# Cross-attention block with a mixture of experts on one core: the last batch's row numbers stored first, its gathers and VectorE's statistics reordered

**Profile.** The page is one execution under the profiler, slowest core; times in us unless marked ns, Lnnn a source line. Parts: engine busy times, 40 slices in busy tenths (PEclk is TensorE's granted clock), DMA queues, the critical chain, the costliest instruction groups (busy, mean ns, idle before and its releaser), DMA issues.

```text
span 207.9 us, 2694 instructions
## 1 busy us (share of the span) xinstructions
PE 199.5 (96%) x858; PEld 155.9 (75%) x858; DVE 152.9 (74%) x306; ACT 99.7 (48%) x157; POOL 105.3 (51%) x82
## 2 busy tenths in 40 slices
PE   7989999999999999799999999999999999999991
PEld 3448768687788878568888888888888888888870
DVE  0399999979899664689898999986377292861832
ACT  3699999986964725206063126204591323142100
POOL 2000389585985957776665782404940105458200
PEclk9999999999999999999999999999999999999998
DMA  5999939366774932736999676999591547640106
GB/s 173 382 421 406 423 116 238 119 152 202 152 115 147 200 99 33 118 54 186 305 298 355 138 151 188 309 404 264 145 289 61 224 183 214 168 175 0 54 0 210
DMA packets 19810, 40.88 MB, mean 197 GB/s; under 512 B 3280, under 2 KB 7376, under 8 KB 18768
## 3 DMA queue, kind: packets, MB, share of 16 engines
q1 hardware_dynamic: 16688, 36.20, 52.2%
q0 software_dynamic: 2816, 4.20, 13.4%
q10 hardware_dynamic: 288, 0.26, 0.4%
HBM read 30.16 MB, written 8.40 MB: 186 GB/s over the span
## 4 chain that ended last, share of the span: by engine, by line
PE 54%; DMA 16%; DVE 13%; issue 5%; ACT 5%; POOL 5%; POOLq 0%; SPq 0%
PE bank L1765 31%; PE bank L1779 16%; DMA x_sb<-y_table,ff_row 8%; DMA y_table<-val 4%; DMA wide_raw<-in_W_t 3%; PE bank L1726 3%; DVE top L1295 3%; PE bank L1752 3%; DVE found L1299 3%; DVE hexp L1270 2%; DVE val L1289 2%; POOL x_sb L857 2%; ACT hexp L970 1%; POOL ff_row L845 1%; POOL ring L832 1%
## 5 line engine op out<-in xcount | busy, mean ns | idle before, releaser
L1765 PE MATMUL bank<-acts,ring 128*128 128x512 f32 x288 | 66.8, 390 | 0.0
L1765 PEld LDWEIGHTS bank<-acts,ring 128*128 128x128 f32 x288 | 53.9, 188 | 11.3 <-DVE ring L1250 0.2
L1701 PE MATMUL bank<-wide,acts 128*128 128x512 f32 x192 | 48.0, 405 | 0.2 <-DVE acts L1278 0.2
L832 POOL TENSOR_TENSOR ring<-ring_raw,ring 128x1024 fp32r<-128x1024 f32 x13 | 32.8, 2531 | 26.5 <-ACT ring L963 15.4
L1701 PEld LDWEIGHTS bank<-wide,acts 128*128 128x128 f32 x192 | 35.8, 188 | 11.1 <-issue 3.3
L1779 PE MATMUL bank<-ring,wide 128*128 128x512 f32 x144 | 33.7, 390 | 0.0
L857 POOL DMA_INDIRECT x_sb<-y_table,ff_row x16 | 27.0, 1690 | 10.2 <-DVE found L1299 3.7
L963 ACT CAST ring<-ring_raw 128x1024 fp32r<-128x1024 f32 x24 | 25.0, 1051 | 14.7 <-DMA ring_raw<-in_gate_up_t 7.4
L1779 PEld LDWEIGHTS bank<-ring,wide 128*128 128x128 f32 x144 | 27.0, 188 | 5.6
L1726 PE MATMUL bank<-ring,first_xnT 128*128 128x512 f32 x96 | 23.6, 396 | 0.5 <-DVE first_xnT L1332 0.5
L838 POOL TENSOR_TENSOR acts<-hexp,acts 128x512 fp32r<-128x512 f32 x8 | 10.8, 1439 | 22.2 <-ACT acts L987 22.2
(11 more groups left out here) (88 smaller groups left out, 233.0 us busy)
## 6 DMA issues: line engine op xcount, KB each, us to landing
ring_raw<-in_gate_up_t SPq DMA_DIRECT2D x16, 512.0 KB, 7.1
x_sb<-in_x SPq DMA_DIRECT2D x4, 1024.0 KB, 13.3
ring_raw<-in_down_t SPq DMA_DIRECT2D x8, 512.0 KB, 8.4
y_table<-val SPq DMA_DIRECT2D x16, 256.0 KB, 4.1
out<-x_sb SPq DMA_DIRECT2D x16, 256.0 KB, 4.3
val<-in_x SPq DMA_DIRECT2D x4, 1024.0 KB
acts_raw<-blocks SPq DMA_DIRECT2D x32, 64.0 KB, 2.5
ctxT<-in_ctx_t SPq DMA_DIRECT2D x4, 256.0 KB, 7.0
```

What stands on the lines that cost most here:

```text
L832: nc.gpsimd.tensor_tensor(ring[:, r % RING, LO, :], ring_raw[:, r % RING, LO, :], ring[:, r % RING, HI, :].bitcast(F32), ALU.subtract).the ...
L1701: last = nc.tensor.matmul(bank[Y_BANK[n]][:, :], hT[:, b % 2, c, w, t * P:(t + 1) * P], W1p[:, c, v, :], start=False, stop=(c == KC - 1 an ...
L1765: last = nc.tensor.matmul(bank[(UP_BANK if half else GATE_BANK)[KC * e + c]][:, :], ring[:, r % RING, w, col:col + P], xnT[:, (e - 1) % 2, ...
```

**Starting point.**

- median of 3 runs: 208.3 us (207.94 to 209.2)
- the profiled execution's own time: 209.65 us
- its span: 207.9 us
- granted TensorE clock, mean: 0.997
- TensorE matmul busy: 199.5 us (96%)
- VectorE / ScalarE / GpSimd busy: 152.9 / 99.7 / 105.3 us
- TensorE's waits for VectorE with over 0.4 us: 1.2 us for `xn` (L1324), 0.8 for `hexp` (L1270), 0.5 for `first_xnT` (L1332)

**Task.**

```python
# x (4, 512, 512), ctx (4, 512, 128); 8 heads of 64; 4 experts
def gat_layer(x, adj, W, a_self, a_neigh, b):
    feat = jnp.einsum('nf,hfo->hno', x, W)
    e = attn_self[:, :, None] + attn_neigh[:, None, :]
    e = jax.nn.leaky_relu(e, 0.2) + MASK_VAL * (1.0 - adj)[None, :, :]
    out = jnp.einsum('hnm,hmo->hno', jax.nn.softmax(e, axis=-1), feat) + b[:, None, :]
    return jax.nn.elu(concat_heads(out))
...
x = x + per_graph(ctx_512, _layernorm(x))      # two gat_layers; the normed x is used as adj
x4 = _layernorm(x).reshape(B, G, 4, H)          # token n goes to expert n % 4
gate, up = split(jnp.einsum('bgeh,ehd->bged', x4, gate_up_proj))
out = jnp.einsum('bgei,eih->bgeh', silu(gate) * up, down_proj)
x = x + out.reshape(B, N, H)
```

**Patch.** Three lists are put in another order; no instruction is added or taken away. On the DMA queue the row numbers of batch 3 are stored ahead of its y tile 12 instead of behind it, and VectorE makes them ahead of y tiles 12 to 15, of which 14 and 15 now come ahead of `x2_stats(0, 2)`. On GpSimd `r_low(4)` moves ahead of the first gather of batch 2; the look-ups of expert 3 of batches 0, 1 and 2 move behind the gathers of expert 2, and `gather(0, 2)` with `follow(1, 2)` behind the gathers of experts 0 and 1 of batch 3. On VectorE the statistics of expert 1 move ahead of two steps of expert 0, `r_low(7)` moves back, and `first_inner(2)`, `normalize(1, 2)` and `normalize(1, 3)` move ahead of the statistics of expert 2.

```diff
@@ sync
             store_y(11)
             load_r(8)
+            store_f(3)
             store_y(12)
-            store_f(3)
             store_y(13)
@@ gpsimd
             follow(2, 0)
             x2_inverse(0, 1)
             follow(2, 1)
-            follow(0, 3)
+            r_low(4)
             gather(2, 0)
-            gather(0, 2)
-            follow(1, 2)
-            r_low(4)
-            x2_inverse(0, 2)
             follow(3, 0)
             follow(3, 1)
-            follow(1, 3)
+            x2_inverse(0, 2)
             gather(3, 0)
             gather(3, 1)
             gather(2, 1)
             x2_inverse(0, 3)
+            follow(1, 2)
+            x2_inverse(1, 0)
+            gather(0, 2)
+            x2_inverse(1, 2)
             gather(1, 2)
             follow(2, 2)
-            x2_inverse(1, 0)
-            follow(2, 3)
             follow(3, 2)
-            x2_inverse(1, 2)
             gather(2, 2)
             gather(3, 2)
+            follow(0, 3)
+            follow(1, 3)
+            follow(2, 3)
             x2_inverse(2, 0)
@@ vector
             find_row(3, 3)
+            rows(3)
             y_value(12)
             y_value(13)
-            rows(3)
+            y_value(14)
+            y_value(15)
             x2_stats(0, 2)
-            y_value(14)
             x2_moments(0, 2)
             first_inner(0)
-            y_value(15)
             normalize(0, 2)
             r_low(5)
             r_low(6)
             turned_low(0, 2)
             first_inner_low(0)
             first_inner(1)
-            r_low(7)
             x2_stats(0, 3)
             x2_moments(0, 3)
             x2_stats(1, 0)
             x2_stats(1, 1)
             normalize(0, 3)
+            x2_moments(1, 0)
+            x2_moments(1, 1)
+            x2_stats(1, 2)
+            x2_stats(1, 3)
             first_inner_low(1)
-            x2_moments(1, 0)
-            x2_stats(1, 2)
-            x2_moments(1, 1)
-            x2_stats(1, 3)
             x2_moments(1, 2)
-            turned_low(0, 3)
+            x2_moments(1, 3)
             normalize(1, 0)
             normalize(1, 1)
+            first_inner(2)
+            turned_low(0, 3)
             output(0, 0)
-            x2_moments(1, 3)
+            normalize(1, 2)
+            normalize(1, 3)
+            r_low(7)
             x2_stats(2, 0)
             x2_moments(2, 0)
-            first_inner(2)
-            normalize(1, 2)
-            normalize(1, 3)
             x2_stats(2, 1)
             turned_low(1, 0)
```

**Effect.** The edit cost 5.6% of the run time.

The changed kernel took 220.5 us (median of 6 runs, 219.07 to 221.21) against 208.8 us for the kernel before beside it: a ratio of 1.0561 with a 95% interval of 1.0515 to 1.0607, so 5.6% or some 11.7 us slower. The span of the profiled execution grew from 207.9 to 218.4 us.

A forecast was written before the change was run, and what follows sets the result against it. The prediction took TensorE, busy for 96% of the span, to bound the kernel. It summed 208.3 - 2.7 (entry of batch 3 to the first expert) + 0.5 (later work held up) = 206.1 us, range 205.0 to 208.3.

The forecast's parts named there:

- the gain at the entry: TensorE where batch 3 enters the first expert, 83.76 to 94.40 us: two waits and slow restarts cost 2.7 us, to be won.
- two waits and the restarts behind them: TensorE, 83.76 to 94.40 us: waits of 1.21 and 0.48 us and slow restarts, 7.9 us of work in 10.6 us.
- the second wait: TensorE's 0.48 us wait at the entry, put down to batch 3's second gather, landing only for the statistics at 88.87 us.
- The first gather of batch 3: Gather (3, 0) on GpSimd: expected near 75 us, 4 us earlier, so both tiles stand ready for TensorE at 85.8 us.
- y tile 15 finished 3 us earlier: Before batch 3's gathers: the change finishes y tile 15 about 3 us earlier.
- The rival that the forecast named: Row numbers land near 74 us; batch 2's inverse root comes 4 to 5 us later; near 211 us; over 1% slower: 0.12.
- that the low part fits where GpSimd idled: GpSimd ahead of batch 2's gather: the 2.4 us low part fits by a 1.80 us idle gap; gather hardly moves.
- the term of 0.5 us for later work held up on VectorE: Gather (1, 2) behind two inverse roots, and expert 2's statistics holding up expert 1's first low parts: 0.5 us lost.

**Why the prediction was wrong.**

The forecast was 206.1 us, the sum of 2.7 us won at the entry of batch 3 to the first expert and 0.5 us given back. The kernel took 220.5 us, 5.6% more than before.

**The main cause** is the new order on GpSimd. It sends the look-ups of expert 2 for batches 2 and 3 together with a 1 MB reload of the context. They took 8.6 us (median) from issue to landing, where before they took 4.2 and 2.6 us, and the gathers behind them came 8.5 us later (102.56 instead of 94.09 us), about half of it by the look-ups' later place on GpSimd (4.3 us) and half by their slower landing (4.8 us). TensorE waited 6.31 us for a low part that VectorE had behind those gathers' statistics, and then did 12 matmuls in 5.46 instead of 2.88 us: 9.1 us in that stretch. A second, separate loss of 3.8 us is a subtraction of GpSimd that held up one of VectorE. With GpSimd's list put back and the rest of the change kept, the kernel was at 1.0028 (0.9984 to 1.0072) of before. So both losses come with that list.

**Right in the main, with some luck in its size: the gain at the entry.** The forecast took 2.7 us from two waits and the restarts behind them. Between the start of the third up projection of expert 0 and the start of expert 1, TensorE took 16.29 us before and 13.70 us after, 2.59 us less, and neither wait is left. But the first loss had brought TensorE there 3.1 us later, and so gave the gathers time. With the low part put back, and TensorE there at its old time, the same stretch took 14.36 us, 1.9 us less than before. The forecast also put the second wait down to batch 3's second gather. In the trace of the kernel before, the statistics begun at 88.87 us are those of batch 2 for expert 1, and their gather was issued at 83.11 us, right behind the two of batch 3; it could come sooner for the same reason, so the misreading cost nothing.

The first gather of batch 3 was issued at 76.82 us, for which the forecast had 75 us. It waited 2.37 us for the y tiles, not for row numbers:

```profile
76.82 2.21 POOL L857 DMA_INDIRECT x_sb<-y_table,ff_row  x1 [2.37 <-DMA y_table<-val]
```

The forecast had y tile 15 finished 3 us earlier. It was done at 72.76 us, as before (72.86), because the held subtraction had kept TensorE from making y; with the low part put back it was done at 68.69 us and the gather issued at 74.71 us. The rival that the forecast named, row numbers that land late and hold batch 2's inverse root, showed itself only in small. With the low part put back and the look-ups of expert 2 moved ahead, VectorE waited 2.15 us for that root and TensorE 1.11 us for batch 2's tile; with the low part put back alone, TensorE waited 0.59 us.

**Wrong: that the low part fits where GpSimd idled.** That step looked at GpSimd's idle time alone. The gather of batch 2 was indeed not held up (63.80 us, 65.09 before), but VectorE was: its subtraction of two SBUF tiles took 3.58 us instead of 0.68 and ended 0.55 us behind GpSimd's. TensorE waited 2.09 us, and 24 matmuls then took 7.34 instead of 5.74 us at a granted clock of 0.76. With that low part put back alone, the ratio fell from 1.0561 to 1.0381; with it moved alone in the kernel before, VectorE's step took 3.59 us and the kernel 1.4% more. Where the subtraction stood before, VectorE ran a `bn_stats` with one input beside it, in its usual 0.69 us. The Trainium skill says in "SBUF — State Buffer", section "Who interferes with whom", that an instruction of VectorE with two SBUF inputs contends with one of GpSimd that reads SBUF, and that one with at most one SBUF input does not, outside the two-port performance modes. The 3.58 us agree with the first half and the 0.69 us with the second. A `tensor_scalar` that reads one tile was held too, though, 1.99 us instead of 0.54 beside another subtraction of GpSimd; no run here shows in which mode it ran.

**Wrong: the term of 0.5 us for later work held up on VectorE.** It was 9 us, and it came at another place. The forecast named the gather of expert 2 for batch 1 and the low parts that expert 1 begins with; these were in time, and TensorE began expert 1 without a wait. What came late were the gathers of expert 2 for batches 2 and 3, and with them the low part for the last down projection of expert 0. The forecast judged where a look-up or gather stands on GpSimd, and took its landing time from the trace before, as though that came with it. It did not ask which transfer would be in flight beside it. Before, the two look-ups in question were issued 5.0 and 1.2 us ahead of the reload, after, 0.1 us ahead and 1.2 us behind. Just ahead of them now stood a look-up and a gather that had been issued before 69 us in the kernel before, and two inverse roots, the second of which waits for the statistics of batch 3 for expert 1. With the reload cut to a quarter and nothing else changed, TensorE's wait of 6.31 us was gone and the ratio fell from 1.0561 to 1.0328. With the low part put back and the look-ups moved ahead of the reload, a gather met it instead: TensorE waited 3.85 us at the start of expert 1, and the ratio was 1.0324; that kernel with a quarter of the reload was at 1.0046. The page "DMA: Bandwidth & Descriptors" of the Trainium skill, section "Issuing engines are not separate DMA queues", says that transfers started by different engines run on the same 16 DMA engines and interleave. The runs agree as far as they go: a look-up that GpSimd issued landed later the more SyncE had in flight, 4.3 us beside 256 KB and 8.6 us beside 1 MB.

**The gain is not there for the taking.** Even with both losses out of the way, no kernel tried was faster than before. With GpSimd's list put back, TensorE waited 1.42 us for the low part of batch 1's inner product in expert 0, which VectorE's new order sets behind statistics that wait for a gather, and 0.56 us for batch 2's tile; before, the two waits were 1.21 and 0.48 us.

Open: the reload was made smaller but not moved, so it isn't shown that another place for it would turn the change into a gain. Nor was it measured how the DMA engines share their time between a look-up and the reload.

**What to carry to other kernels.**

When a transfer with a short latency moves in an order, look up what else will be in flight at its new place: here 1 MB that nobody waited for soon turned look-ups of 4.2 and 2.6 us into ones of 8.6 us, and the waits came out 20 us later on an engine with 2.4 us to spare. An idle engine's gap is free for an instruction only if it also leaves the neighbours alone: before moving a GpSimd instruction that reads SBUF, read what VectorE does in that gap, and keep it off steps with two SBUF inputs that TensorE waits for; a `tensor_scalar` with one was held here as well. And price a wait of TensorE by the matmuls behind it as well, with a chance and not as a certainty.

**What the hardware showed.**

- Two subtractions, VectorE's begun 0.66 us ahead by the records and GpSimd's behind it: GpSimd's ran in 2.37 us, VectorE's, 0.68 us alone, took 3.58 or 3.59 us. That is more than GpSimd's whole run, and came alike in three kernels.
- A `tensor_scalar` of VectorE that reads one tile, 0.54 us alone, took 1.99 us beside a GpSimd subtraction in the changed kernel, 2.10 us with the low part put back, and 3.05 us with the look-ups early and the reload small. Each time it ended 0.3 us behind GpSimd's.
- What the granted clock does behind a wait is not fixed by the wait's length. Behind 2.09 us in the changed kernel it was 0.76 over the next 7.2 us, behind 2.21 us in the kernel with a quarter of the reload and 2.08 us in the one with the low part moved alone it stayed at 1.00. Behind the long ones, 6.31 and 7.11 us, it was 0.50 and 0.58, and the 12 matmuls took 5.46 and 4.87 us instead of 2.88. The rows for the first 2 us waits, the kernel with the quarter first:

```profile
64.30:70.00 5.70, 5.70 (x25) 1.00 0.33 48
```

```profile
63.50:69.20 5.70, 5.66 (x25) 1.00 0.39 58
```
